# Neighbourhood-attention kernel: the position-bias columns picked on chip by one-hot matmuls, the bias table in DRAM reordered

### Which function is being tuned?

```python
attn = jnp.einsum('bnhwd,bnhwijd->bnhwij', q, Kw)
# bih, biw: row and column offset of each key from its query, 0..12
attn = attn + rpb[:, bih, biw][None]          # rpb: [4 heads, 13, 13]
attn = jax.nn.softmax(attn.reshape(Bb, HEADS, Hh, Ww, k * k), -1)
```

### What was edited?

The bias goes to the chip as a matrix of 52 rows (head and row offset) by 13 column offsets. TensorE turns it (13 by 52), and a column of ones is kept beside it. GpSimd sets up `pick`, 14 one-hot matrices (one for each of the frame's 14 key columns) of 13 by 24 (column class and query column), by nine copies out of an identity matrix that is loaded too; 14 matmuls then give `picked`: for each of the 24 queries the bias of each key column, and a one where the key lies in the window. ScalarE copies the two banks, and GpSimd makes 1e30 minus 1e30 times that one, minus the bias, in `columns`. The 12 row transfers read `columns` in SBUF in place of `cdram`. `tdram` is ordered so that all that one partition of `tab` takes is one run. The 24 transfers and the fill of `cdram` on ScalarE's queue, and VectorE's negation, are gone. On GpSimd the new work stands ahead of the power that gives `gn_scale`, and on TensorE ahead of the matmul of the group averages.

```diff
@@ -115,7 +115,7 @@
         EBX_ZERO, RANK_SET = 1, 1 + NE
         LATE_IN = 16 * (5 + T)
         small_in = sem("small_in")
-        SMALL_IN = 16 * 3
+        SMALL_IN = 16 * 4
 
 
         NORMS = (2, 3, 4, 5)
@@ -289,7 +289,7 @@
         bq = sb(attn_mem, "bq", [P, 1])
         bk = sb(attn_mem, "bk", [P, 1])
         Q = sb(attn_mem, "Q", [P, 2, 2 * STRIPS, NQ])
-        tab = sb(attn_mem, "tab", [P, 2, HEADS, 3, NK])
+        tab = sb(attn_mem, "tab", [P, 2, 3, HEADS, NK])
         V = sb(attn_mem, "V", [CHK, NCH, STRIPS, P])
         v_in = [sem(f"v_in{s}") for s in range(STRIPS)]
         v_out = [sem(f"v_out{i}") for i in range(VBUFS)]
@@ -385,8 +385,15 @@
             w1c = sb(mem, "w1c", [P, P])
             w3g = sb(mem, "w3g", [P, P])
             far = sb(mem, "far", [P, 3 * NK])
-            rpb_in = sb(mem, "rpb_in", [HEADS, 2 * K - 1, 2 * K - 1])
-            rpb_neg = sb(mem, "rpb_neg", [HEADS, 2 * K - 1, 2 * K - 1])
+            SPAN, COLS = 2 * K - 1, 3 * QC
+            RPBN = HEADS * SPAN
+            rpb_in = sb(mem, "rpb_in", [SPAN, RPBN + 1])
+            rpb_rows = sb(mem, "rpb_rows", [RPBN, SPAN])
+            unit = sb(mem, "unit", [RPBN, RPBN])
+            pick = sb(mem, "pick", [SPAN, KC, COLS])
+            picked = sb(mem, "picked", [COLS, KC, RPBN + 1])
+            farther = sb(mem, "farther", [COLS, KC])
+            columns = sb(mem, "columns", [COLS, HEADS, SPAN * KC])
             bvc = sb(mem, "bvc", [P, 1])
             b1 = sb(mem, "b1", [P, 1])
 
@@ -422,15 +429,18 @@
             gsum = KP[0][:, 0:2]
             w1c_ps, w3c_ps, wpz_ps = (PREP[1][:, k * P:(k + 1) * P] for k in range(3))
             row_ps = PREP[0][0:1, P:3 * P].rearrange("p (k c) -> p k c", k=2)
-            cdram = nc.dram_tensor("column_bias", [3, HEADS, QC, 2 * K - 1, KC], F32, kind="Internal").ap()
-            tdram = nc.dram_tensor("bias_table", [3, HEADS, 3, QR, QC, NK], F32, kind="Internal").ap()
+            tdram = nc.dram_tensor("bias_table", [QR, 3, QC, 3, HEADS, NK], F32, kind="Internal").ap()
+            PICKED = [bank[0:COLS, 0:KC // 2 * (RPBN + 1)].rearrange("p (k n) -> p k n", k=KC // 2) for bank in (VP[0], TB[0])]
 
             x_in = [sem(f"x_in{c}") for c in range(XPARTS)]
             kept_in, prep_ready = sem("kept_in"), sem("prep_ready")
 
-            pool_set, table_steps, columns_set = sem("pool_set"), sem("table_steps"), sem("columns_set")
+            pool_set, table_steps, column_steps = sem("pool_set"), sem("table_steps"), sem("column_steps")
+            RPB_TURNED = KP[1][0:SPAN, 0:RPBN]
+            PICK_ZERO, PICK_SET, PICK_TURNED, PICK_MADE, PICK_COPIED = 2, 11, 12, 14, 16
+            COLUMNS_MADE = PICK_COPIED + 2
             SET_ALL = 12
-            COLUMNS_OUT, TABLE_OUT = 16 * (3 + 3 * QC), 16 * (3 + 3 * QC + 3 * QR)
+            FAR_OUT, TABLE_OUT = 16 * 3, 16 * (3 + 3 * QR)
             TABLE_IN = TABLE_OUT + 16 * STRIPS
             gn_stats, gn_steps, gn_mom, gn_avg = (sem(n) for n in ("gn_stats", "gn_steps", "gn_mom", "gn_avg"))
             gn_var, gn_rstd, gn_done = (sem(n) for n in ("gn_var", "gn_rstd", "gn_done"))
@@ -457,30 +467,32 @@
                     if c == 2:
                         for n in range(3):
                             part = slice(n * 3 * NK, (n + 1) * 3 * NK)
-                            sp.dma_start(tdram.rearrange("c h r a b k -> (c h r a b k)").rearrange("(p n) -> p n", p=P)[:, part],
+                            sp.dma_start(tdram.rearrange("a c b r h k -> (a c b r h k)").rearrange("(p n) -> p n", p=P)[:, part],
                                          far[:]).then_inc(table_steps, 16)
                     part = slice(c * NBLK // XTPARTS, (c + 1) * NBLK // XTPARTS)
                     sp.dma_start(xT[:, part, :], xt[:, part, :]).then_inc(xt_in[c], 16)
 
-                sp.wait_ge(table_steps, COLUMNS_OUT)
+                sp.wait_ge(table_steps, FAR_OUT)
+                sp.wait_ge(column_steps, COLUMNS_MADE)
                 for rc, r0 in enumerate((0, QR, H - QR)):
                     for qr in range(QR):
                         start = min(max(r0 + qr - R, 0), H - K)
                         at, idx = start - (r0 - R), start - (r0 + qr) + K - 1
-                        sp.dma_start(tdram[:, :, rc, qr, :, at * KC:(at + K) * KC].rearrange("c h q n -> (c h) q n"),
-                                     cdram[:, :, :, idx:idx + K, :].rearrange("c h q a k -> (c h) q (a k)")
-                                     ).then_inc(table_steps, 16)
+                        sp.dma_start(tdram[qr, :, :, rc, :, at * KC:(at + K) * KC].rearrange("c q h n -> (c q) h n"),
+                                     columns[:, :, idx * KC:(idx + K) * KC]).then_inc(table_steps, 16)
                 sp.wait_ge(table_steps, TABLE_OUT)
                 for s in range(STRIPS):
                     cc = 0 if s == 0 else 2 if s == STRIPS - 1 else 1
-                    sp.dma_start(tab[s % HALF * NQ:(s % HALF + 1) * NQ, s // HALF].rearrange("p h r k -> p (h r) k"),
-                                 tdram[cc].rearrange("h r a b k -> (a b) (h r) k")).then_inc(table_steps, 16)
+                    sp.dma_start(tab[s % HALF * NQ:(s % HALF + 1) * NQ, s // HALF].rearrange("p r h k -> p (r h k)"),
+                                 tdram[:, cc].rearrange("a b r h k -> a b (r h k)")).then_inc(table_steps, 16)
 
                 for i in range(groups_of(NBLK - 1)[0]):
                     values_out(sp, i, vtok[:, i])
 
             @block.gpsimd
             def _(pool):
+                nc.gpsimd.memset(pick[:], 0.0).then_inc(column_steps, 1)
+                nc.gpsimd.memset(rpb_in[:, RPBN:RPBN + 1], 1.0).then_inc(column_steps, 1)
                 nc.gpsimd.memset(far[:], FAR).then_inc(pool_set, 1)
                 nc.gpsimd.memset(halfneg[:], -0.5).then_inc(pool_set, 1)
                 nc.gpsimd.memset(ones3[:], 1.0).then_inc(pool_set, 1)
@@ -496,10 +508,32 @@
                 nc.gpsimd.memset(KEY[:, R:R + H, R + W:PW], 0.0).then_inc(pool_set, 1)
 
 
+                pool.wait_ge(small_in, SMALL_IN)
+                pool.wait_ge(column_steps, PICK_ZERO)
+                for cc, c0 in enumerate((0, QC, W - QC)):
+                    starts = [min(max(c0 + qc - R, 0), W - K) for qc in range(QC)]
+                    inner = [qc for qc in range(QC) if starts[qc] == c0 + qc - R]
+                    q0, n = inner[0], len(inner)
+                    every = pick[:]
+                    diagonal = bass.AP(every.tensor, every.offset + cc * QC + q0 * (COLS + 1),
+                                       [list(every.ap[0]), [COLS + 1, n], [COLS, K]])
+                    nc.gpsimd.tensor_copy(diagonal, unit[0:SPAN, R:R + K].unsqueeze(1).broadcast_to([SPAN, n, K])
+                                          ).then_inc(column_steps, 1)
+                    for qc in sorted(set(range(QC)) - set(inner)):
+                        at, idx = starts[qc] - (c0 - R), starts[qc] - (c0 + qc) + K - 1
+                        nc.gpsimd.tensor_copy(pick[:, at:at + K, cc * QC + qc], unit[0:SPAN, idx:idx + K]).then_inc(column_steps, 1)
+
                 nc.gpsimd.memset(EBX[:], 0.0).then_inc(late_set, 1)
                 for e in range(NE):
                     nc.gpsimd.memset(rank[:, :, e:e + 1], float(NE - e)).then_inc(late_set, 1)
 
+
+                pool.wait_ge(column_steps, PICK_COPIED)
+                nc.gpsimd.tensor_scalar(farther[:], picked[:, :, RPBN], -FAR, FAR, ALU.mult, ALU.add).then_inc(column_steps, 1)
+                pool.wait_ge(column_steps, PICK_COPIED + 1)
+                nc.gpsimd.tensor_tensor(columns[:].rearrange("p h (a k) -> p k (h a)", k=KC),
+                                        farther[:].unsqueeze(2).broadcast_to([COLS, KC, RPBN]), picked[:, :, 0:RPBN],
+                                        ALU.subtract).then_inc(column_steps, 1)
 
                 pool.wait_ge(pool_set, 2)
                 pool.wait_ge(gn_var, 1)
@@ -530,19 +564,15 @@
 
             @block.scalar
             def _(act):
-                act.dma_start(rpb_in[:], rpb).then_inc(small_in, 16)
+                act.dma_start(rpb_rows[:], rpb.rearrange("h a b -> (h a) b")).then_inc(small_in, 16)
+                act.dma_start(unit[:], kept[0:RPBN, len(VEC) + P:len(VEC) + P + RPBN]).then_inc(small_in, 16)
                 act.dma_start(row[:], rows).then_inc(small_in, 16)
                 act.dma_start(own_band[:], own).then_inc(small_in, 16)
-                act.wait_ge(pool_set, 1)
-                act.dma_start(cdram.rearrange("c h q a k -> (c h q) (a k)"), far[0:96, 0:13 * KC]).then_inc(columns_set, 16)
-                act.wait_ge(columns_set, 16)
-                act.wait_ge(w_scaled, 1)
-                for cc, c0 in enumerate((0, QC, W - QC)):
-                    for qc in range(QC):
-                        start = min(max(c0 + qc - R, 0), W - K)
-                        at, idx = start - (c0 - R), start - (c0 + qc) + K - 1
```

(22 more changed lines are left out.)

### Where does the old version spend its time?

How to read it: one execution, slowest core, us unless ns; L and a number is a source line. 1 busy time by engine, 2 the same in 40 slices (tenths; PEclk the granted TensorE clock), 3 DMA queues, 4 the chain that set the end, 5 groups by cost and what they waited for, 6 DMA issues and landing times. The chain is left out here.

```text
span 282.9 us, 9099 instructions; the slowest of 8 cores (275.5 to 282.9 us)
## 1 busy us (share of the span) xinstructions
PE 225.5 (80%) x3173; PEld 168.4 (60%) x3173; DVE 201.8 (71%) x1027; ACT 166.4 (59%) x504; POOL 150.2 (53%) x195
## 2 busy tenths in 40 slices
PE   0040639797999999999999997977999967898994
PEld 0040417574768686777768775657888754854331
DVE  0730499873777888988989975795687763776984
ACT  0000337895998677686769872936788654444553
POOL 5000398495975859577585973554445550021443
PEclk9999999999999999999999999995999999999987
DMA  7992036925243222260000000000000000000002
GB/s 194 281 286 50 13 47 129 242 77 134 84 122 83 83 86 83 83 138 11 2 5 6 3 2 2 2 1 0 1 3 0 0 2 0 3 0 0 1 0 75
DMA packets 23113, 16.54 MB, mean 58 GB/s; under 512 B 4199, under 2 KB 21660, under 8 KB 23068
## 3 DMA queue, kind: packets, MB, share of 16 engines
q1 hardware_dynamic: 21600, 15.86, 21.8%
q10 hardware_dynamic: 1468, 0.11, 0.3%
HBM read 12.11 MB, written 4.31 MB: 58 GB/s over the span
## 5 line engine op out<-in xcount | busy, mean ns | idle before, releaser
L170 POOL TENSOR_TENSOR rs<-ve,halfneg 128x4 f32<-128x4 f32 x32 | 33.0, 1030 | 50.1 <-DVE ve L162 49.9
L981 ACT ACTIVATE E<-S,smin 128x140 f32<-128x140 f32 x128 | 51.1, 403 | 6.1 <-DVE smin L919 5.2
L877 POOL TENSOR_TENSOR FR<-E,erec 128x280 f32<-128x280 f32 x64 | 40.9, 654 | 6.4 <-DVE erec L928 6.1
L1046 PE MATMUL PP<-keep,FR 128*112 128x128 f32 x256 | 37.5, 279 | 3.7 <-DVE PT L908 2.2
L919 DVE CUSTOM_DVE_ANT_0 S<-SP,tab 128x140 f32<-128x140 f32 x128 | 32.9, 295 | 4.5 <-PE SP L1034 4.5
L1046 PEld LDWEIGHTS PP<-keep,FR 128*112 128x112 f32 x256 | 26.7, 133 | 13.9 <-issue 7.3
L908 ACT ACTIVATE PT<-PP 112x512 f32<-112x512 f32 x32 | 18.9, 592 | 16.9 <-PE PP L1046 16.7
L1034 PE MATMUL SP<-KEY,Q 32*32 32x140 f32 x1024 | 23.0, 287 | 1.9 <-PEq L381 1.1
L981 ACT ACTIVATION_READ_ACCUMULATOR E<-S,smin 128x1 f32 x128 | 24.4, 191 | 0.0
L908 DVE COPY PT<-PP 112x512 f32<-112x512 f32 x32 | 21.9, 685 | 0.0
L514 POOL TENSOR_TENSOR rT<-xT,wide_rows 128x512 f32<-128x512 f32 x8 | 11.2, 1411 | 15.1 <-ACT wide_rows L580 15.1
(11 more groups left out here) (307 smaller groups left out, 597.1 us busy)
## 6 DMA issues: line engine op xcount, KB each, us to landing
V<-values SPq DMA_DIRECT2D x72, 56.0 KB
att<-in_x SPq DMA_DIRECT2D x4, 512.0 KB, 7.4
xT<-in_xt SPq DMA_DIRECT2D x4, 512.0 KB, 14.8
values<-vtok SPq DMA_DIRECT2D x9, 224.0 KB, 3.0
tab<-bias_table SPq DMA_DIRECT2D x8, 210.0 KB
bias_table<-far SPq DMA_DIRECT2D x3, 210.0 KB
EW<-in_expw SPq DMA_DIRECT2D x1, 512.0 KB
out<-oT SPq DMA_DIRECT2D x4, 128.0 KB, 1.8
```

Of the source, the lines that this page charges most:

```text
L170: inc(nc.gpsimd.tensor_tensor(rs[k][:, m, :], ve[k][:, m % 2, :], halfneg[:], ALU.pow), f"rs{k}")
L877: nc.gpsimd.tensor_tensor(frames[:, g % DEEP], E[:, g % DEEP], erec[:, g % DEEP, :].unsqueeze(2).broadcast_to([P, 2, NK]), ALU.mult).then_ ...
L981: nc.scalar.activation(E[:, g % DEEP, t, :], S[:, g % DEEP, t, :], ACT.Exp, bias=smin[:, g % DEEP, t:t + 1], scale=-1.0, accum_out=esum[:, ...
L1046: ins = nc.tensor.transpose(PP[g % 2][0:CHK, at:at + P], FR[:, g % DEEP, (2 * t + c) * CHK:(2 * t + c + 1) * CHK], ident)
```

### How long did it take before?

| | us |
|---|---|
| measured, median of 3 runs (lowest to highest) | 283.16 (282.68 to 283.66) |
| the profiled execution: its own time | 284.68 |
| the profiled execution: span of the slowest core | 282.9 |
| spans of the eight cores | 275.5 to 282.9 |
| busy in that span: PE, DVE, ACT, POOL | 225.5, 201.8, 166.4, 150.2 |

### Faster or slower?

Change in run time: -3.4%.

The kernel after the change takes 273.66 us (median), where the kernel before took 283.35 us beside it: a ratio of 0.9662, 95% interval 0.9647 to 0.9676, 9.7 us less. The forecast was 274.0 us. One of the four runs after fell, at 284.30 us, into a slow state, with a lower granted clock on one half of the cores (0.89 to 0.91); the ratios are of fast runs alone.

What follows compares the result with a forecast made beforehand. The prediction took the 24 transfers on ScalarE's queue to bound the kernel where the change acts. TensorE 12.0 us earlier, less 3.0 for the new chain, saves 9.0 us: 274.0 us, range 270.0 to 278.0.

Steps and rivals of the forecast that it cites:

- an earlier front moves the whole rest: Bands after the front: paced by the engines, first score waits 4.55 us for TensorE, so an earlier start carries through.
- TensorE would go on 12.0 us earlier: TensorE's wait for ScalarE's W (11.99 us): gone if the 24 transfers went away at no cost, 12.0 us earlier.
- the new chain ahead of `gn_scale`: New work ahead of gn_scale on GpSimd: ends at 17.9 us, gn_scale 3.0 us later than its 14.94 before.
- The small inputs: Start of the new chain: landed at 6.85 us before, estimated at 7.5 us with one load more.
- the nine copies: GpSimd's copies that set up pick: half of 0.56 us each, 2.3 us in all, to 9.8 us.
- ScalarE's table load: ScalarE's first work, 1.3 us before; counted in the new chain, within 2.0 us with transpose and a copy.
- the way to the matmuls: In the new chain, transpose, table load and a copy: 2.0 us, to 11.8 us.
- The matmuls: TensorE's 14 columns in the new chain: bounded by 7.8 us, estimated at 3.0 us, to 14.8 us.
- GpSimd's two operations: End of the new chain on GpSimd: 2.0 us for 728 columns, 0.3 for the small one, to 17.9 us.
- the 3.0 us: Delay of gn_scale, put down to the new chain ahead of it on GpSimd; subtracted from the 12.0 us.
- the 9.0 us: Whole kernel: predicted saving, 12.0 us less 3.0 us.
- the table stays off the path: The bias table: its rows no longer wait for the 24 transfers, so it does not hold up the kernel.

### Why was the prediction right, and which of its terms missed?

The main cause: before, ScalarE issued 24 small transfers from 10.4 to 28.9 us ahead of its first computing, and TensorE stood 12.0 us for what ScalarE had to deliver. The change took these issues away, TensorE's waiting matmul started 9.6 us earlier on the slowest core, the first score came 9.6 us earlier, and the time fell by 9.7 us (283.35 to 273.66). With the 24 transfers put back on ScalarE's queue, without any use, the kernel took 285.74 us: the whole gain gone.

- That an earlier front moves the whole rest was right. From TensorE's matmul to the first score it took 36.1 us before and 36.1 after, and from the first to the last score 96.1 and 96.2.
- That TensorE would go on 12.0 us earlier, if the transfers went away at no cost, was right for the core that was read, which had the longest wait of the eight; on the others it was 7.3 to 11.4 us, in the median of all 10.7. With the transfers on SyncE's queue and nothing new ahead of `gn_scale`, TensorE went on at 19.14 us on the slowest core, 11.8 earlier, and in the median 10.2 earlier.
- That the new chain ahead of `gn_scale` would give 3.0 us back is the term that missed. Its end was met (`gn_scale` at 17.45 on the slowest core, against a forecast of 17.9, 2.5 us later than before), by luck, as its parts were not. The small inputs were there at 10.2 us, not 7.5 (7.2 to 10.3 over the cores). Against that, the nine copies took 1.3 us and not 2.3; and ScalarE's table load, which the sum put into the chain, ran at 2.38 us while ScalarE waited anyway, so the way to the matmuls took 0.7 us and not 2.0. The matmuls took 2.7 us (forecast 3.0) and GpSimd's two operations 1.7 (forecast 2.3). Some 2.7 us too little stood against some 3 too much.
- The step that failed is that the 3.0 us were put down to GpSimd's order alone. On the slowest core the statistics of x, on which `gn_scale` also waits, were done 1.1 us later than on the slowest core before (15.92 against 14.79), and `columns` added 1.4. Over the cores `columns` cost `gn_scale` 0.3 to 1.4 us, in the median 1.1 (an estimate from when the statistics were done, and from what VectorE's held operations take elsewhere). Differences of that size come without the chain too: with the transfers on SyncE's queue and nothing new ahead of it, `gn_scale` came at 16.6 us in the median, where it came at 15.7 before and 16.8 after the change.
- On four of the eight cores this delay has a cause that the prediction did not have: while GpSimd worked on `columns`, one of VectorE's operations on the statistics was held up (on one core 1.30 us in place of 0.16). Taking GpSimd's two operations out of the way of `gn_scale` gave nothing (274.78 us): VectorE's weight scaling then ran beside GpSimd's operations and took 3.87 us in place of 0.28.
- So, over the cores, the 9.0 us came close to the measured 9.7 with two terms that were both too large: a wait of 10.7 us in the median and not 12.0, and a cost of about 1.1 and not 3.0. That they cancel is luck too.
- That the table stays off the path was right for the change, but it is a condition, not a side remark. With the transfers on SyncE's queue the table's loads came at 44.0 us, as late as before, the values' stores behind them ended at 59.5, all engines waited for that, and only 3.1 us of 283.97 were gained. Before the change the lateness of the table was hidden behind that of ScalarE. Making the columns on chip cured both, since SyncE could write the table from 21.3 us on in place of 32.3.
- The one-run order is not what made the gain: with the old order and 36 row transfers the first score still came at 56.62 us. That run took 276.46 us, about a quarter of the gain less; its slowest core lost 3.5 us in the attention stage, for a reason that the trace does not show.

### What carries over to other kernels?

Look at what an engine's sequencer issues ahead of its first computing: 24 transfers of 1.4 KB cost ScalarE 18.5 us in which it shows as neither busy nor waiting for another engine, and the price is read at the others ("idle, released by ACT"). Before moving such issues to another queue, list what stands behind them there: moved to SyncE they cost the same 18.45 us, and the stores behind them became the end of the stage. A stall has to be removed together with the one that it hides, here the late table. And work that moves to GpSimd can hold up VectorE (here 3.87 us for an operation of 0.28): look there for operations that take longer than elsewhere.

### What was not expected of the hardware?

The reordered table, one run of 6.7 KB for each partition, loads more slowly than the old one of 560-byte runs. The windows with the loads of `tab` under way, after the change and before it:

```profile
31.00:36.80 5.80, 4.26 (x14) 3.23 (x15) 5.56 (x29) 3.28 (x7) 5.24 (x5) 0.50 0.23 86
```

```profile
45.00:48.00 3.00, 3.00 (x20) 2.49 (x20) 2.93 (x14) 2.48 (x7) 2.67 (x2) 1.00 0.90 190
```

The columns are length, busy us of PE, PEld, DVE, ACT and POOL, then granted clock, DMA share and GB/s. (A clock as low as the 0.50 in the first row, 1.2 GHz, was granted on two cores in this stretch; the way from TensorE's matmul to the first score took 36.1 us on this core all the same.) With one run each, the DMA engines were 23% busy and 86 GB/s moved; with twelve short runs 90% and 190 GB/s. The Trainium skill (DMA: Bandwidth & Descriptors, "Why a DMA increments its semaphore by 16 and not by 1") says that a transfer uses the largest number of engines up to 16 that divides the slowest dimension of both sides. The new source has 4 query rows as its slowest dimension and the old one 32 queries, which by that rule makes 4 and 16 of 16 engines (an estimate); the shares of 0.23 and 0.90 agree. It costs nothing here, since nobody waits for the table until 57 us.
